# Causal mask of layer 0's transposed scores: PE's additive mask, or GpSimd zeroing the exponentials

## Chip, cores and metric

The kernel runs on one core of one Trainium2 chip. The metric is the device time of one launch in microseconds (us). The engines are PE (TensorE), DVE (VectorE), ACT (ScalarE), POOL (GpSimd) and SP (SyncE, which only issues DMAs here). PE's matmuls write PSUM; DVE and ACT read PSUM and SBUF; POOL reads and writes SBUF.

## Reference, cut to what matters

A two-layer transformer over 16 sequences of 256 tokens, width 128. The change lies in the attention of layer 0, with 16 heads of depth 8:

```python
scores = jnp.einsum('bshi,bthi->bsth', q, k)
mask = jnp.where(jnp.arange(s)[None, :] > jnp.arange(s)[:, None], -jnp.inf, 0.0)
scores = (scores + mask[None, :, :, None]) / math.sqrt(d)
weights = jax.nn.softmax(scores, axis=2)
wv = jnp.einsum('bsth,bthi->bshi', weights, v).reshape(b, s, d)
x = x + wv @ Wo + moe(xn)          # top-2 of 8 experts
```

After it come layer 1's retention attention and its feed-forward network over 8 experts.

## The kernel before

There are no engine-crossing barriers: each engine runs its own written-out program, and semaphores tie them together. Layer 0's attention works on 64 groups of four heads (`G0 = 64`; four groups make one sequence, `GPB0 = 4`). Every engine walks "slots" in step; slot n does parts of several groups. `run_slots` writes slots 0 to 15 out, then a loop body of 8 slots (16 to 23, one pass), then a `middle` (layer 0's experts), then 24 to 31 (one pass), a loop of three passes over 8 slots (32 to 55), and the last 8 slots written out. A loop of one pass has a constant counter, so `known(g)` holds in slots 0 to 31 and 56 to 63.

In slot n PE does, in this order: `scores(n+3)`, the query-by-key scores that only serve the row maximum (with a mask, L1547 and L1550, which stays); `turn_out(n-2)`, two transposes; `turn_max(n+2)`; `scores_t(n)`, the transposed scores (mask L1580 and L1583, then L1587 and L1590), with the negated maximum folded in as one more row of the contraction; in slots with n mod 4 = 2 `turn_heads`, with n mod 4 = 3 `attention_out`; then `weigh(n-1)`, probabilities times values: eight matmuls, four over the keys 0 to 127 (L1604) and four over the keys 128 to 255 (L1608). The eight `v_ring` columns of ones behind the values make the softmax denominator in the same matmuls.

`scores_t` has one buffer of three PSUM banks, so it waits for the exponential of the group before (`exp_done`). `probs` has two buffers. `weigh(g)` waits for `exp_done` of g, for `o_evac` of g-1 and for `wv_put` of g-1, which DVE's `divide(g-1)` sets.

DVE in slot n: `row_max_first(n+3)` (L1180), `divide(n-2)` (L1249, L1251), `row_max_second(n+3)` (L1184), and then what else falls in the slot. `scores(n+4)` waits for `max_done`, which `row_max_second(n+3)` sets, since the scores have a single buffer too. The other work of DVE in these slots: `count_ahead` and `pick_places` in slot 3 (L1113 to L1121), `index_in` in slot 4, eight `mark_rows` in slots 5 to 12 (L1137), `weigh_experts` in slot 10 (L1155 to L1157), `index_out` in slot 13, `add_attention` in each slot with n mod 4 = 3 (L1259), and in the loop of slots 32 to 55 `add_expert` in slots with n mod 4 = 2 and 3 (L1272, four instructions each that read two SBUF tiles) and `stats_of` in those with 3 (L1280).

ACT in slot n: `negate_max(n+2)`, the exponential of group n (L830), in some slots `put_heads0`, and `evacuate(n-1)` (L810).

POOL runs a loop of its own over sequences: it waits for `pv_done` of a sequence's last group and copies values of a later sequence into `v_ring` (`put_values`, L631). In between it makes `of_tile` (`mark_tiles`, L641 and L643), which PE's `find_slots` of slot 13 needs, gathers the tokens of the experts (`collect`, 16 indirect DMAs, L649, before `middle`) and scatters the experts' results (`give_back`, 16 indirect DMAs, L656, after it).

Of the kernel before, what the change touches and what calls it, by code (L numbers as in the profile page):

```python
# [40 lines left out]
RING = 8  # L41
PAIRS = RING // 2
# [13 lines left out]
def build(nc, a, out):  # L56
    ctx = ExitStack()
    with ctx:
# [169 lines left out]
        mrow_in = [sem(f"mrow_in{r}") for r in range(4)]  # L228
        st_done, exp_done, pv_done, o_evac = sem("st_done"), sem("exp_done"), sem("pv_done"), sem("o_evac")
# [48 lines left out]
        def run_slots(eng, total, slot, middle=None, peel=1, tail=0):  # L278

            for n in range(peel * RING):  # L280
                slot((0, n))
            last = total // RING - 1
            stretches = [(peel, last)] if middle is None else [(peel, MIDDLE), (MIDDLE, MIDDLE + 1), (MIDDLE + 1, last)]
            for k, (first, end) in enumerate(stretches):
                if k == 1:
                    middle()
                with eng.Fori(first, end) as i:
                    for r in range(RING):
                        slot((i, r), late=k == 2)
            for n in range(total - RING, total + tail):  # L290
                slot((0, n), late=True)

# [314 lines left out]
        def _(pool):  # L607
# [51 lines left out]
            for b in range(B - 2):  # L659
                pool.wait_ge(pv_done, (b + 1) * GPB0)  # L660
                put_values(b + 2, b % 2)
                if b == 0:
                    mark_tiles()
                if b == 2:
                    pool.wait_ge(indexed, 1)
                    wait_kept(pool, 1)
                if b in (2, 3):
                    collect((b - 2) * ST // 2, (b - 1) * ST // 2)
                if b == MIDDLE * RING // GPB0 - 1:
                    pool.wait_ge(cleared, CLEARS * 16)  # L670
                    for e in range(E):
                        give_back(e)
# [837 lines left out]
        def _(pe):  # L1510
# [61 lines left out]
            def scores_t(g):  # L1572
# [5 lines left out]
                else:  # L1578
                    pe.wait_ge(max_done, 2)
                nc.tensor.matmul(ps_st(0).rearrange("p (h k) -> p h k", h=GH), ident_h[:, :],  # L1580
                                 mask_kq[:, :].unsqueeze(1).broadcast_to([P, GH, P]), start=True, stop=False, skip_group_check=True)
                for c in (1, 2):
                    nc.tensor.matmul(ps_st(c).rearrange("p (h k) -> p h k", h=2)[:, :, 0:P], ident_h[:, :],  # L1583
                                     mask_kq[:, :].unsqueeze(1).broadcast_to([P, 2, P]), start=True, stop=False, skip_group_check=True)
                pe.wait_ge(mrow_in[r % 4], div(g, 4) * 16 + 16)
                for h in range(GH):
                    nc.tensor.matmul(ps_st(0)[:, h * P:(h + 1) * P], ks[:, h, P:S], qs[:, h, P:S],  # L1587
                                     start=False, stop=True, skip_group_check=True)
                for h in range(GH):
                    last = nc.tensor.matmul(ps_st(1 + h // 2)[:, h % 2 * S:(h % 2 + 1) * S], ks[:, h, 0:P], qs[:, h, :],  # L1590
                                            start=False, stop=True, skip_group_check=True)
                last.then_inc(st_done, 1)

            def weigh(g):

                k, u = at(g, GPB0), at(g, RING) // GPB0
                pe.wait_ge(exp_done, num(g) + 1)
# [5 lines left out]
                for h in range(GH):  # L1603
                    nc.tensor.matmul(ps_o[32 * h:32 * h + 2 * HD0, :], v_ring[:, u, 0, k * GH + h, :],  # L1604
                                     probs[:, at(g, 2), 1 + h // 2, h % 2 * S:(h % 2 + 1) * S],
                                     start=True, stop=False, skip_group_check=True)
                for h in range(GH):
# [362 lines left out]
```

## Time and profile before

| | us |
|---|---|
| median of 3 runs | 882.52 |
| lowest, highest | 881.43, 885.66 |
| the profiled execution's own time | 882.32 |
| its span in the profile | 880.5 |
| busy: PE, DVE, ACT, POOL | 771.6, 605.3, 430.7, 252.5 |

The profile is of one execution. Its span is 1.8 us shorter than the time of that same execution. Layer 0's attention takes the stretch from 66 to about 360 us, with the experts between 174 and 204 us.

### The profile page before, as it was taken

To read this page: it belongs to the slowest core of one execution; us is meant where nothing else is said; L and a number is where in the kernel's file an instruction comes from. 1 tells how busy PE (TensorE), PEld (TensorE's weight loads), DVE (VectorE), ACT (ScalarE), POOL (GpSimd) and SP (SyncE) were. 2 spreads that over 40 slices of the span, in tenths; PEclk is the share of its full clock that TensorE was granted. 3 is DMA by queue.
4 is the path that set the end of the run, shared out by engine and by line. 5 is a ranking of instruction groups with operands and counts; after the bars stand their busy time and mean duration, and the time that the engine had idled before them with its cause. 6 is when DMAs were issued, how large, how long until landed. Compare 5 with 4: busy or idle time off the path is not lost.

```text
span 880.5 us, 18284 instructions
## 1 busy us (share of the span) xinstructions
PE 771.6 (88%) x5940; PEld 599.9 (68%) x5940; DVE 605.3 (69%) x1203; ACT 430.7 (49%) x844; POOL 252.5 (29%) x256
## 2 busy tenths in 40 slices
PE   3658799999999998657758889999999999999997
PEld 2435577686676665546546658888888888888886
DVE  7885896655687776679846867666666666666665
ACT  2552445545555555567646654444444444444442
POOL 4350105204200000068458653312121212121211
PEclk9995999999999999689979989999999999999999
DMA  5974543302433342188998626111212121112100
GB/s 173 252 220 141 193 154 100 96 25 77 123 104 114 105 126 64 37 257 256 254 225 217 172 70 158 59 58 50 58 49 58 50 58 49 59 47 60 49 16 13
DMA packets 80167, 97.86 MB, mean 111 GB/s; under 512 B 8048, under 2 KB 55792, under 8 KB 80112
## 3 DMA queue, kind: packets, MB, share of 16 engines
q1 hardware_dynamic: 78368, 94.78, 37.7%
q0 software_dynamic: 1024, 2.10, 0.8%
q8 instruction: 32, 0.52, 0.3%
q10 hardware_dynamic: 720, 0.27, 0.1%
q14 instruction: 23, 0.19, 0.1%
HBM read 70.64 MB, written 22.15 MB: 105 GB/s over the span
## 4 chain that ended last, share of the span: by engine, by line
PE 62%; DVE 15%; issue 9%; POOL 5%; DMA 3%; ACT 3%; SPq 1%; DVEq 1%; POOLq 0%; ACTq 0%
PE ps L1733 20%; PE ps L1878 20%; DVE m L1184 5%; PE ps L1556 3%; DVE m L1180 3%; PE ps L1547 2%; PE ps L1604 2%; PE ps L1553 2%; PE ps L1550 1%; PE ps L1590 1%; DMA w_first<-in_w_first 1%; PE ps L1699 1%; POOL qk_p L625 1%; DMA qk_parts<-qk_p 1%; DVE qk_rest L1334 1%
## 5 line engine op out<-in xcount | busy, mean ns | idle before, releaser
L1441 DVE SCALAR_TENSOR_TENSOR f_l<-ps,f_h 128x512 fp32r<-128x512 f32 x256 | 176.0, 691 | 113.9 <-ACT f_h L923 112.7
L923 ACT ACTIVATE f_h<-ps 128x512 fp32r<-128x512 f32 x256 | 153.1, 598 | 196.6 <-PE ps L1733 196.6
L1733 PE MATMUL ps<-x_hl,w_h 128*128 (+1 forms) x512 | 201.1, 393 | 0.0
L748 POOL TENSOR_TENSOR acc<-acc,yt 128x512 f32<-128x512 f32 x55 | 70.9, 1289 | 250.8 <-DVE yt L1479 250.8
L830 ACT ACTIVATE probs<-ps 128x1536 f32<-128x1536 f32 x64 | 92.8, 1451 | 55.0 <-PE ps L1590 52.5
L1733 PEld LDWEIGHTS ps<-x_hl,w_h 128*128 128x128 f32 x512 | 96.7, 189 | 19.7
L1878 PE MATMUL ps<-f_h,w_l 128*128 128x512 f32 x256 | 100.2, 392 | 0.0
L1878 PE MATMUL ps<-f_l,w_h 128*128 128x512 f32 x256 | 100.2, 391 | 0.0
L1878 PE MATMUL ps<-f_h,w_h 128*128 128x512 f32 x256 | 100.1, 391 | 0.0
L1733 PE MATMUL ps<-x_hl,w_l 128*128 (+1 forms) x256 | 100.0, 391 | 0.0
L1180 DVE TENSOR_REDUCE m<-ps 128x4 f32<-128x512 f32 x64 | 44.2, 690 | 65.1 <-PE ps L1556 64.3
L1184 DVE TENSOR_REDUCE m<-ps 128x4 f32<-128x1024 f32 x64 | 77.7, 1214 | 0.0
L631 POOL COPY v_ring<-v_all 128x128 f32<-128x128 f32 x32 | 10.5, 357 | 201.5 <-PE ps L1608 201.5
L1878 PEld LDWEIGHTS ps<-f_l,w_h 128*128 128x128 f32 x256 | 48.4, 189 | 10.1
L1878 PEld LDWEIGHTS ps<-f_h,w_l 128*128 128x128 f32 x256 | 48.2, 188 | 10.0
L1878 PEld LDWEIGHTS ps<-f_h,w_h 128*128 128x128 f32 x256 | 48.2, 188 | 10.0
L1733 PEld LDWEIGHTS ps<-x_hl,w_l 128*128 128x128 f32 x256 | 48.3, 189 | 9.7
L804 ACT ACTIVATE m_neg<-ps 8x128 bf16<-8x128 f32 x64 | 17.0, 266 | 70.1 <-PE ps L1570 70.1
L1604 PE MATMUL ps<-probs,v_ring 128*16 128x256 f32 x512 | 40.5, 388 | 8.0 <-DVE wv_tok L1251 8.0
L1372 DVE TENSOR_TENSOR sc<-ps,upto 128x1024 f32<-128x1024 f32 x32 | 38.9, 1218 | 6.0 <-PE ps L1769 5.6
L1479 DVE SCALAR_TENSOR_TENSOR yt<-ps,b,gate_b 128x512 f32<-128x512 f32 x56 | 41.6, 743 | 1.4 <-PE ps L1878 1.4
L1556 PE MATMUL ps<-k_st,q_st 72*128 72x256 bf16 x256 | 40.7, 284 | 0.0
(228 smaller groups left out, 1492.7 us busy)
## 6 DMA issues: line engine op xcount, KB each, us to landing
gate_b<-gate_rows SPq DMA_DIRECT2D x64, 256.0 KB, 3.2
qk_parts<-qk_p SPq DMA_DIRECT2D x32, 384.0 KB, 3.3
k_st<-qk_parts SPq DMA_DIRECT2D x32, 288.0 KB
q_st<-qk_parts SPq DMA_DIRECT2D x96, 96.0 KB
q_st<-qk_parts SPq DMA_DIRECT2D x32, 192.0 KB, 4.2
k_st<-qk_parts SPq DMA_DIRECT2D x16, 384.0 KB, 5.0
y_tok<-zero SPq DMA_DIRECT2D x8, 512.0 KB, 3.0
w_raw<-in_w_e SPq DMA_DIRECT2D x16, 256.0 KB, 4.2
```

Of the source, the lines that this page charges most:

```text
L748: nc.gpsimd.tensor_tensor(acc[:, :], acc[:, :], yt[:, e % 2, :], ALU.add).then_inc(summed, 1)
L830: nc.scalar.activation(probs[:, at(g, 2), :, :], ps[:, 3:6, :], ACT.Exp, scale=float(D) ** -0.5)\
L923: nc.scalar.activation(r32(f_h[:, m % 4, :]), ps[:, m % 4, :], ACT.Relu).then_inc(f_hi, 1)
L1180: nc.vector.tensor_reduce(m8[:, at(g, 2), :, 0], ps[:, first, :].rearrange("p (h k) -> p h k", h=GH), AX.X, ALU.max)
L1184: nc.vector.tensor_reduce(m8[:, at(g, 2), :, 1], ps[:, first + 1:first + 3, :].rearrange("p c (h k) -> p (c h) k", h=2), AX.X, ALU.max).th ...
L1372: nc.vector.tensor_tensor(sc[:, u, 0:2, :].rearrange("p c (h t) -> p (c h) t", h=GH), ps[:, 3 * u:3 * u + 2, :].rearrange("p c (h t) -> p ...
L1441: nc.vector.scalar_tensor_tensor(out=r32(f_l[:, m % 4, :]), in0=ps[:, m % 4, :], scalar=0.0, in1=f_h[:, m % 4, :], op0=ALU.max, op1=ALU.su ...
L1479: nc.vector.scalar_tensor_tensor(out=acc[:, :] if e == 0 else yt[:, e % 2, :], in0=ps[:, 4 + e % 2, :], scalar=b2[:, e:e + 1], in1=gate_b[ ...
L1556: last = nc.tensor.matmul(dst(1 + h // 2)[:, h % 2 * S:(h % 2 + 1) * S], qs[0:R0, h, P:S], ks[0:R0, h, :], start=False, stop=True, skip_gr ...
L1604: nc.tensor.matmul(ps_o[32 * h:32 * h + 2 * HD0, :], v_ring[:, u, 0, k * GH + h, :], probs[:, at(g, 2), 1 + h // 2, h % 2 * S:(h % 2 + 1) ...
L1733: last = nc.tensor.matmul(dst, r32(lhs[i]), r32(rhs[j]), start=(k == 0), stop=(k == 2))
L1878: last = nc.tensor.matmul(ps[:, 4 + e % 2, :], r32(w[i]), r32(fs[:, m % 4, :]), start=(c == 0 and k == 0), stop=(c == FC - 1 and k == 2))
```

## The change

In groups 0 to 13 and 32 to 63 (46 of 64) PE issues no mask matmuls in `scores_t`; the products start the accumulation. ACT takes the exponential of all scores. POOL then sets the exponentials above the diagonal to zero with two `affine_select` instructions of 128 x 512 elements each: first the diagonal blocks of the keys 0 to 127 (`early_cut`), then those of the keys 128 to 255 (`late_cut`). `weigh` waits for `early_cut` ahead of its first four matmuls and for `late_cut` ahead of its last four. Groups 14 to 31 keep the mask matmuls (`by_table`). POOL's program becomes 64 written-out slots: its other work moves to fixed slots. `put_values` comes in slots 5, 9, 13 and so on behind a wait for the weighing two groups earlier, `mark_tiles` in slot 5, two gathers per slot in slots 14 to 21, two scatters per slot in slots 24 to 31, always behind the two selects of that slot where there are any.

```diff
--- before.py
+++ after.py
@@ -39,6 +39,8 @@
 MIDDLE = 3
 GPB0 = H0 // GH
 RING = 8
+COLLECTS = 14
+GIVES = MIDDLE * RING
 PAIRS = RING // 2
 R0 = 9 * HD0
 R1 = 8 * HD1
@@ -226,6 +228,7 @@
         stack_in = [sem(f"stack_in{r}") for r in range(PAIRS)]
         s_done, max_done, mtr_done, mneg_done = sem("s_done"), sem("max_done"), sem("mtr_done"), sem("mneg_done")
         mrow_in = [sem(f"mrow_in{r}") for r in range(4)]
+        early_cut, late_cut = sem("early_cut"), sem("late_cut")
         st_done, exp_done, pv_done, o_evac = sem("st_done"), sem("exp_done"), sem("pv_done"), sem("o_evac")
         o_turned, wv_put, wv_mm = sem("o_turned"), sem("wv_put"), sem("wv_mm")
         inverted = sem("inverted")
@@ -289,6 +292,14 @@
                         slot((i, r), late=k == 2)
             for n in range(total - RING, total + tail):
                 slot((0, n), late=True)
+
+        def by_table(g):
+
+            return known(g) and COLLECTS <= num(g) < GIVES + RING
+
+        def cut(g):
+
+            return num(g) + 1 - (0 if known(g) and num(g) < COLLECTS else GIVES + RING - COLLECTS)
 
         def half_ring(g, after):
 
@@ -656,20 +667,32 @@
                     pool.indirect_dma_start(out=y_tok, out_offset=bass.IndirectOffsetOnAxis(ap=tok_out[:, c:c + 1], axis=0),
                                             in_=y_sb[:, c, :], in_offset=None, bounds_check=2 * N - 1, oob_is_err=False).then_inc(y_out, 16)
 
-            for b in range(B - 2):
-                pool.wait_ge(pv_done, (b + 1) * GPB0)
-                put_values(b + 2, b % 2)
-                if b == 0:
+            def cut_off(tiles, done):
+
+                nc.gpsimd.affine_select(tiles, tiles, pattern=[[0, GH], [1, P]], compare_op=ALU.is_ge, fill=0.0, base=0, channel_multiplier=-1)\
+                  .then_inc(done, 1)
+
+            def slot(g, late=False):
+                if not by_table(g):
+                    pool.wait_ge(exp_done, num(g) + 1)
+                    cut_off(probs[:, at(g, 2), 1:3, :].rearrange("p c (h k) -> p (c h) k", h=2)[:, :, 0:P], early_cut)
+                    cut_off(probs[:, at(g, 2), 0, :].rearrange("p (h k) -> p h k", h=GH), late_cut)
+                if g[1] % GPB0 == 1 and past(g, GPB0 + 1) and within(plus(g, GPB0 - 1), G0):
+                    pool.wait_ge(pv_done, num(g) - 1)
+                    put_values(div(plus(g, GPB0 - 1), GPB0), (g[1] // GPB0 + 1) % 2)
+                if known(g) and num(g) == 5:
                     mark_tiles()
-                if b == 2:
+                if known(g) and num(g) == COLLECTS:
                     pool.wait_ge(indexed, 1)
                     wait_kept(pool, 1)
-                if b in (2, 3):
-                    collect((b - 2) * ST // 2, (b - 1) * ST // 2)
-                if b == MIDDLE * RING // GPB0 - 1:
+                if known(g) and COLLECTS <= num(g) < COLLECTS + ST // 2:
+                    collect(2 * (num(g) - COLLECTS), 2 * (num(g) - COLLECTS) + 2)
+                if known(g) and num(g) == GIVES:
                     pool.wait_ge(cleared, CLEARS * 16)
-                    for e in range(E):
-                        give_back(e)
+                if known(g) and GIVES <= num(g) < GIVES + E:
+                    give_back(num(g) - GIVES)
+            for n in range(G0):
+                slot((0, n))
 
 
             def last_parts(b, v):
@@ -1577,24 +1600,28 @@
                     pe.wait_ge(exp_done, num(g))
                 else:
                     pe.wait_ge(max_done, 2)
-                nc.tensor.matmul(ps_st(0).rearrange("p (h k) -> p h k", h=GH), ident_h[:, :],
-                                 mask_kq[:, :].unsqueeze(1).broadcast_to([P, GH, P]), start=True, stop=False, skip_group_check=True)
-                for c in (1, 2):
-                    nc.tensor.matmul(ps_st(c).rearrange("p (h k) -> p h k", h=2)[:, :, 0:P], ident_h[:, :],
-                                     mask_kq[:, :].unsqueeze(1).broadcast_to([P, 2, P]), start=True, stop=False, skip_group_check=True)
+                if by_table(g):
+                    nc.tensor.matmul(ps_st(0).rearrange("p (h k) -> p h k", h=GH), ident_h[:, :],
+                                     mask_kq[:, :].unsqueeze(1).broadcast_to([P, GH, P]), start=True, stop=False, skip_group_check=True)
+                    for c in (1, 2):
+                        nc.tensor.matmul(ps_st(c).rearrange("p (h k) -> p h k", h=2)[:, :, 0:P], ident_h[:, :],
+                                         mask_kq[:, :].unsqueeze(1).broadcast_to([P, 2, P]), start=True, stop=False, skip_group_check=True)
                 pe.wait_ge(mrow_in[r % 4], div(g, 4) * 16 + 16)
                 for h in range(GH):
                     nc.tensor.matmul(ps_st(0)[:, h * P:(h + 1) * P], ks[:, h, P:S], qs[:, h, P:S],
-                                     start=False, stop=True, skip_group_check=True)
+                                     start=not by_table(g), stop=True, skip_group_check=True)
                 for h in range(GH):
                     last = nc.tensor.matmul(ps_st(1 + h // 2)[:, h % 2 * S:(h % 2 + 1) * S], ks[:, h, 0:P], qs[:, h, :],
-                                            start=False, stop=True, skip_group_check=True)
+                                            start=not by_table(g), stop=True, skip_group_check=True)
                 last.then_inc(st_done, 1)
 
             def weigh(g):
 
                 k, u = at(g, GPB0), at(g, RING) // GPB0
-                pe.wait_ge(exp_done, num(g) + 1)
+                if by_table(g):
+                    pe.wait_ge(exp_done, num(g) + 1)
+                else:
+                    pe.wait_ge(early_cut, cut(g))
                 if k == 0:
                     pe.wait_ge(v_here, div(g, GPB0) + 1)
                 if past(g, 1):
@@ -1604,6 +1631,8 @@
                     nc.tensor.matmul(ps_o[32 * h:32 * h + 2 * HD0, :], v_ring[:, u, 0, k * GH + h, :],
                                      probs[:, at(g, 2), 1 + h // 2, h % 2 * S:(h % 2 + 1) * S],
                                      start=True, stop=False, skip_group_check=True)
+                if not by_table(g):
+                    pe.wait_ge(late_cut, cut(g))
                 for h in range(GH):
                     last = nc.tensor.matmul(ps_o[32 * h:32 * h + 2 * HD0, P:S], v_ring[:, u, 1, k * GH + h, :],
                                             probs[:, at(g, 2), 0, h * P:(h + 1) * P],
```

## Rows read from the trace of the kernel before

**Rows 1.** Page, then a stretch: length, busy PE, PEld, DVE, ACT, POOL, clock, DMA.
```profile
PE 771.6 (88%) x5940; PEld 599.9 (68%) x5940; DVE 605.3 (69%) x1203; ACT 430.7 (49%) x844; POOL 252.5 (29%) x256
...
235.00:340.00 105.00, 99.65 (x1166) 71.32 (x1159) 78.44 (x188) 57.18 (x90) 3.71 (x14) 1.00 0.36 110
```

**Rows 2.** Timeline of slot 25: start, duration, engine, line, operation [idle before <- releaser].
```profile
207.10 0.69 DVE L1180 TENSOR_REDUCE m<-ps 128x4 f32<-128x512 f32 x1 [1.44 <-PE ps L1556]
...
209.36 0.39 PE L1547 MATMUL ps<-mask_qk,ident_h 128*128 128x512 bf16 x1
```

**Rows 3.** The chain that ended last, slots 1 and 26: start, duration, piece.
```profile
84.34 0.43 PE ps L1583 x2
...
211.17 0.22 PE ps L1583 x2
```

**Rows 4.** Groups of POOL: by line, then single lines (ns minimum/median/maximum).
```profile
L748 POOL TENSOR_TENSOR acc<-acc,yt 128x512 f32<-128x512 f32 x55 | 70.9, 1289 | 250.8 <-DVE yt L1479 250.8
...
L615 POOL MEMSET zero<- 128x512 f32 x1 | 0.5, 528 | 0.0
...
L631 POOL COPY v_ring<-v_all x32: 281/293/1217, 65.1 to 328.1; 128x128 f32<-128x128 f32 x32
...
L685 POOL COPY v_ring<-v x11: 386/394/600, 422.1 to 494.8; 128x256 f32 x8, 128x256 f32<-128x256 f32 x3
```

**Rows 5.** Timeline, DVE and POOL at once, near 105, 118 and 478 us.
```profile
105.21 1.93 POOL L643 TENSOR_TENSOR of_tile<-in_tile,places 128x1024 bf16<-128x1024 bf16 x1
105.31 2.92 DVE L1137 TENSOR_TENSOR of_row<-r_s,places 128x1024 bf16<-128x1024 f32 x1
...
117.73 1.21 DVE L1137 TENSOR_TENSOR of_row<-r_s,places 128x1024 bf16<-128x1024 f32 x1
117.88 1.22 POOL L631 COPY v_ring<-v_all 128x128 f32<-128x128 f32 x1 [10.74 <-PE ps L1608]
...
477.69 1.27 POOL L694 TENSOR_TENSOR w_raw<-w_raw,w_first 128x512 f32<-128x512 f32 x1
478.13 1.11 DVE L1397 TENSOR_TENSOR x<-x,at_ring 128x256 f32 x1 [0.65 <-ACT at_ring L978]
478.92 0.92 POOL L735 TENSOR_TENSOR order<-order,p  x1
```

**Rows 6.** Timeline of slots 34 and 35, ACT and DVE.
```profile
241.75 1.45 ACT L830 ACTIVATE probs<-ps 128x1536 f32<-128x1536 f32 x1 [0.74 <-PE ps L1590]
242.44 1.13 DVE L1272 SCALAR_TENSOR_TENSOR x<-y_top,pick_p,x  x4
243.95 0.69 DVE L1180 TENSOR_REDUCE m<-ps 128x4 f32<-128x512 f32 x1 [0.38 <-PE ps L1556]
...
245.49 1.45 ACT L830 ACTIVATE probs<-ps 128x1536 f32<-128x1536 f32 x1 [0.83 <-PE ps L1590]
...
246.40 1.14 DVE L1272 SCALAR_TENSOR_TENSOR x<-y_more,pick_p,x  x4
...
248.47 0.68 DVE L1180 TENSOR_REDUCE m<-ps 128x4 f32<-128x512 f32 x1
```

**Rows 7.** Timeline of slots 3 and 10, ACT and DVE.
```profile
93.81 1.45 ACT L830 ACTIVATE probs<-ps 128x1536 f32<-128x1536 f32 x1 [0.83 <-PE ps L1590]
94.50 1.10 DVE L1113 TENSOR_TENSOR_SCAN r_a<-ones_t,r_a 128x32 f32<-128x32 f32 x8
...
124.25 1.45 ACT L830 ACTIVATE probs<-ps 128x1536 f32<-128x1536 f32 x1 [0.83 <-PE ps L1590]
...
125.75 1.22 DVE L1137 TENSOR_TENSOR of_row<-r_s,places 128x1024 bf16<-128x1024 f32 x1
```

**Rows 8.** The chain that ended last, slot 62.
```profile
346.75 0.39 ACT o_ring L810
...
347.19 0.44 PE ps L1664 x2
347.62 0.22 PE ps L1580
```

## The prediction

> **What bounds the kernel now.** I read the page's busy rows first, then the busy times of the stretch that the change touches, then the chain that ended last, and last the timeline slot by slot. PE is busy 88% of the span and 99.65 of 105 us between 235 and 340 us, DVE 78.44 [rows 1]: from this alone, taking work off PE looks like a gain of its whole length. The timeline says otherwise. In slot 25 `row_max_first` starts at 207.10 and the next group's scores start at 209.36, as `row_max_second` ends; DVE then waits again for those scores (1.44 us before it at the slot's start) [rows 2]. 2.26 us of DVE and some 1.3 us of scores make a closed loop of 3.56 us, since the scores have one buffer. PE's other work, the mask among it, fills the 2.26 us in which DVE works, and ends about when DVE does. So a quiet slot has two bounds almost level, and only the DVE loop stays when PE's part shrinks. In the slots 34, 35, 38, 39 and so on to 55, DVE also adds the experts' rows; those are longer, and there DVE alone decides: before `row_max_first` it idles 0.38 us in slot 35 and not at all in slot 36 [rows 6].
>
> **What is removed.** Three matmuls per group: 0.22 us for L1580 [rows 8] and 0.22 us for the two of L1583 [rows 3], 0.43 us together at full clock, over 46 groups 20 us of PE. At the half clock of slot 1 L1583 alone takes 0.43 us [rows 3], so 0.85 us. On the path lies little of it:
> - Slot 1 is a PE chain at half clock: 0.85 us less, of which a part is lost if the clock rises at the same moment as before; I take 0.6.
> - Slots in which PE ends later than DVE (those with `turn_heads` or `attention_out`): by comparing, slot by slot, the end of L1608 with that of L1184, I find 0.3 us in the early groups, 0.43 in slot 13 (where `find_slots` follows `scores_t`) and 0.3 over slots 32 to 60. Together 1.0.
> - Slots 61 to 63 have no scores left; the chain runs over the exponential, `evacuate` (0.39 us), `turn_out` (0.44), the mask and `scores_t` [rows 8]. Four masks of 0.43 lie on it, 1.7 us. In slot 60 the selects hold up DVE's `add_expert` (below) and with it the `divide` that the next weighing waits for; I leave 1.0.
> Removed from the path: 0.6 + 1.0 + 1.0 = 2.6 us. Elsewhere the mask's going only makes PE wait for DVE.
>
> **What is added on POOL.** Two `affine_select` of 128x512 f32 per group, one SBUF input. The trace has none. Bounds are the memset of 128x512, 0.53 us, which reads nothing, and the tensor_tensor of 128x512 with two inputs, 1.29 us. The nearest row is POOL's copy, also one input in and one out: 0.28 us at 128 columns and 0.39 at 256, so 0.21 more for another 256 columns: c = 0.60 us [rows 4]. The Trainium skill, GPSIMD Engine Reference, Elementwise — side-by-side cycle accounting, gives 769 ns for 512 elements in a tight loop unrolled four times; by it the sum below would be some 2.8 us more (0.34 us for a pair, about eight times).
>
> Is the latency hidden? Without the mask the exponential of slot n ends 0.43 us earlier, some 3.8 us after the slot's scores start, and POOL follows within 0.1. The selects end 1.2 us later, at 5.0; the first half of `weigh` comes in the next slot about 3.56 + 3.0 = 6.6, the second at 7.0. A pair up to 2.0 us long would be covered, and with 2 x 1.29 the second half still is. The wait costs nothing in ordinary slots.
>
> **Where it costs: DVE instructions with two SBUF inputs.** L1137 began 0.10 us after POOL's L643 and took 2.92 us in place of 1.21. A POOL copy that began 0.15 us behind an L1137 took 1.22 in place of 0.28. L1397 (0.42 us of work by its size) waited 1.11 us in all beside POOL's L694 and then went ahead of POOL's next instruction, which was stretched to 0.92 [rows 5]. So one of the two stands still for the other's whole instruction, a copy is enough, and they take turns. The Trainium skill, SBUF — State Buffer, Who interferes with whom, says the same of a DVE instruction with two SBUF inputs and a GpSimd one that reads SBUF, and that the first to issue holds the shared pair for its whole instruction; it speaks against this change, and the trace agrees with 2.92 against 1.21 us. The row maxima read PSUM and are free of it. `add_expert` reads two SBUF tiles.
> - Slot 34: the exponential ends at 243.20, without the mask at 242.77; the selects ask from 242.85. L1272 runs from 242.44 to 243.57 in four pieces, two of them are over by 243.0. By turns, both selects fall before the last piece: 2c = 1.20 later, less the 0.38 that DVE idles: 0.82 [rows 6].
> - Slot 35: the selects ask at 246.60 and end at 247.80; `add_expert` would start about 246.45 + 0.82 = 247.3, so it waits 0.5, and nothing is idle to take it up [rows 6].
> - So 1.3 us for each of six such pairs (slots 34 to 55): 7.8 us. In slots 39 and 47 DVE idles some 0.3 us at the loop's end, which takes up 0.6: 7.2 us.
> - Slot 3: the scans start at 94.50 and read two SBUF tiles; the exponential of group 3 ends at 95.26, less 0.43, so both selects fall into them: 1.2 us [rows 7].
> - Slots 10 and 11: exponential to 125.70 less 0.43; the selects, 125.35 to 126.6, hold up `weigh_experts`' last product and L1137, which in before ran 125.75 to 126.97: 0.9, and 0.2 in slot 11: 1.1 us [rows 7]. In the other slots with `mark_rows` DVE comes first and POOL waits, with time in hand.
>
> **What is moved.** `mark_tiles` (two of 1.9 us, the row at 105.21 [rows 5]) goes behind the selects of group 5. DVE's first `mark_rows` gains the 1.7 us that it now loses to it, but POOL is then busy from about 107 to 111 or 112, and the selects of group 6, whose weighing is due about 111.5, come after it, the second behind a further `mark_rows`: about 2.5 us late. Net 0.8 us slower. The gathers now end with slot 21's pair, after the weighing of group 19, some 166 us; `middle` starts at 175, so they stay hidden. The scatters end some 2 us later, near 229 us; SP wants them for slot 32 at 231. Both cost nothing; if the last were 3 us late, SP's maxima behind it have a slot in hand. `put_values` keeps its distance. The longer POOL program costs nothing that a row shows.
>
> **Sum.** -2.6 (masks) + 7.2 (experts' slots) + 1.2 (slot 3) + 1.1 (slots 10, 11) + 0.8 (`mark_tiles`) = +7.7 us. On the profiled execution's 882.32 us (its span 880.5 and 1.8 around it), 0.2 below the median, that is 890.0.
>
> **Rivals.**
> 1. Not slower: the selects don't hold DVE up in `add_expert`'s four pieces and the scans, because DVE's back-to-back instructions keep the port and POOL waits (as the copy at 117.88 did [rows 5]; against it the turn taken at 478.92). Then -2.6 - 0.7 (the tail's rest) + 0.8 = -2.5: 879.8. If group 6's selects are in time too, 877.3. It decides if POOL gets in at most once in a pair of slots.
> 2. Half: POOL gets in for one select only, the second finds DVE's pieces queued. Slot 34 then loses 0.2, slot 35 0.5, six times 4.2, less 0.6; slots 3 and 10 0.9; with 0.8 and -2.6 this is +2.7: 885.0.
> 3. The select costs 1.29 us as a two-input instruction [rows 4]: per pair of slots 2.58 - 0.38 + 0.5 = 2.7, six times 16.2; slots 3, 10 and 11 5.0; slot 6 2.5; the masks -2.2: +21.5, 903.8.
> 4. PE's clock. With 0.43 us less per slot PE is idle more, but in slots 35 and 36 it already waits on DVE and the granted clock stays 1.00 through 235 to 340 us [rows 1]. If it halved for some 20 us of layer 0, PE's part of a slot would double and some 15 us be lost: 905.
>
> **How the numbers follow.** Forecast (c from 0.53 to 0.8, by turns) 0.50; rival 1 0.20; rival 2 0.14; rival 3 0.11; rival 4 and others 0.05. The forecast's own range: with c 0.53 the sum is 1.1 us less, with 0.8 3.3 more, and the two small terms of slots 5 to 11 may miss by 1.5: 887 to 895. The range that is to hold 8 times in 10 reaches into rival 1 and part of rival 3: 879.5 to 900. A measurement of this kernel tells about 0.5%, 4.4 us, from no change: 878.1 to 886.9. Faster is the lower part of rival 1: 0.10. Same: the rest of rival 1, rival 2 and the forecast's lower edge: 0.29. Slower 0.61.
>
> **What would show it.** In the profile after: the select's mean, 0.6 us; L1272 in the loop stretched from 0.34 us to about 0.9 for one or two of its four pieces, beside a select; the slot pairs 34 and 35 1.3 us longer, quiet slots still 3.56; L1113 and slot 10's L1137 longer; L1604 waiting on a select in slot 7 alone; PE's busy time some 19 us less with the clock as now. I am wrong if L1272 stays at 0.34, or if quiet slots change their length, which would mean that the scores and row maxima are not the loop I take them for.

## The result: 1.5% slower, 12 us

| | before | changed |
|---|---|---|
| median of the runs | 882.0 us (881.43 to 885.66, 4 runs) | 894.13 us (892.71 to 901.76, 4 runs) |
| ratio, 95% interval | | 1.0146 [1.0083, 1.021] |
| profiled execution: time, span | 882.32, 880.5 us | 894.53, 892.8 us |
| granted clock from 235 to 340 us | 1.00 | 0.93 |

The forecast was 890.0 us. Ratios leave out one run of e3_neither, 888.82 us, which is over 1.5% above that kernel's fastest. The page of the changed kernel (its busy line and its selects, the last numbers before the idle time being total and mean) answers to [rows 1]:

```profile
PE 765.3 (86%) x5802; PEld 594.0 (67%) x5802; DVE 613.5 (69%) x1203; ACT 432.2 (48%) x844; POOL 311.6 (35%) x348
L672 POOL TENSOR_SCALAR_AFFINE_SELECT probs<-probs 128x512 f32<-128x512 f32 x92 | 60.3, 678 | 142.8 <-ACT probs L853 142.8
```

PE lost 138 matmuls, yet its busy time fell by 6.3 us only: part of what is left ran at half clock. The stretch of [rows 1] again, with two short ones inside it:

```profile
235.00:340.00 105.00, 87.56 (x983) 60.83 (x981) 78.37 (x170) 52.51 (x80) 32.80 (x60) 0.93 0.33 100
252.00:258.00 6.00, 4.15 (x47) 3.02 (x45) 4.15 (x12) 2.10 (x3) 1.51 (x3) 0.90 0.57 172
258.00:264.00 6.00, 6.00 (x43) 3.79 (x42) 2.28 (x5) 2.09 (x3) 1.69 (x4) 0.53 0.19 61
```

From 252 to 258 us PE is idle for 1.85 of 6 us; in the next 6 us its clock is 0.53, it is busy throughout, and DVE waits.

The timeline of slots 34 to 36 (changed kernel; L1295 is `add_expert`, L1203 `row_max_first`, L1631 `weigh`, L1611 `scores_t`) answers to [rows 6]:

```profile
247.11 1.88 DVE L1295 SCALAR_TENSOR_TENSOR x<-y_top,pick_p,x  x4
247.51 1.33 POOL L672 TENSOR_SCALAR_AFFINE_SELECT probs<-probs 128x512 f32<-128x512 f32 x2 [1.95 <-ACT probs L853]
249.18 0.69 DVE L1203 TENSOR_REDUCE m<-ps 128x4 f32<-128x512 f32 x1 [0.19 <-DVE x L1295]
...
251.07 1.22 POOL L672 TENSOR_SCALAR_AFFINE_SELECT probs<-probs 128x512 f32<-128x512 f32 x2 [2.22 <-ACT probs L853]
251.62 1.60 DVE L1295 SCALAR_TENSOR_TENSOR x<-y_more,pick_p,x  x4
...
255.35 0.62 PE L1631 MATMUL ps<-probs,v_ring 128*16 128x256 f32 x8 [1.66 <-DVE wv_tok L1274]
...
258.75 0.63 PE L1611 MATMUL ps<-q_st,k_st 73*128 73x128 bf16 x4
```

The four pieces of `add_expert` take 1.88 and 1.60 us in place of 1.13 and 1.14. In slot 34 both selects fall among them; in slot 35 the selects began 0.55 us before the first piece, which waits for the second of them. PE then waits 1.66 us ahead of the weighing in slot 36. In before that wait is 0.37 us:

```profile
249.67 0.62 PE L1604 MATMUL ps<-probs,v_ring 128*16 128x256 f32 x8 [0.37 <-DVE wv_tok L1251]
```

Of the 1.29 us more, 0.47 is DVE's lateness and 0.82 the work that PE no longer has: with the mask gone and no select (e3 below) the wait is 1.19 us. In slot 37, the one behind it, `scores_t` runs at half clock (0.63 us for four products; 0.39 in slot 35).

The same pieces grouped by line (ns minimum/median/maximum): with no select beside it a piece takes 0.34 us, with one at most 0.72 and 0.81.

```profile
L1295 DVE SCALAR_TENSOR_TENSOR x<-y_top,pick_p,x x32: 339/345/721, 247.1 to 369.7; - x24, 128x128 f32<-128x128 f32 x8
L1295 DVE SCALAR_TENSOR_TENSOR x<-y_more,pick_p,x x32: 336/340/812, 251.6 to 372.2; - x24, 128x128 f32<-128x128 f32 x8
```

Early in layer 0 (L1136 the scans, L652 and L654 the two parts of `mark_tiles`, L1160 `mark_rows`), to be held against [rows 5] and [rows 7]:

```profile
94.53 2.00 DVE L1136 TENSOR_TENSOR_SCAN r_a<-ones_t,r_a 128x32 f32<-128x32 f32 x8
94.93 1.27 POOL L672 TENSOR_SCALAR_AFFINE_SELECT probs<-probs 128x512 f32<-128x512 f32 x2 [1.96 <-ACT probs L853]
...
108.82 1.89 POOL L652 TENSOR_TENSOR of_tile<-in_tile,places 128x1024 bf16<-128x1024 bf16 x1
109.90 1.88 DVE L1160 TENSOR_TENSOR of_row<-r_s,places 128x1024 bf16<-128x1024 f32 x1
110.67 2.90 POOL L654 TENSOR_TENSOR of_tile<-in_tile,places 128x1024 bf16<-128x1024 bf16 x1
...
113.53 2.79 POOL L672 TENSOR_SCALAR_AFFINE_SELECT probs<-probs 128x512 f32<-128x512 f32 x3
114.21 0.62 PE L1631 MATMUL ps<-probs,v_ring 128*16 128x256 f32 x8 [1.39 <-POOL probs L672]
115.78 0.41 PE L1637 MATMUL ps<-probs,v_ring 128*16 128x128 f32 x8 [0.94 <-POOL probs L672]
```

The scans are 0.90 us longer beside two selects. Group 6's selects come only behind L654, and both halves of its weighing wait for them: 1.39 and 0.94 us.

**Where the 12 us lie.** In each profiled execution I take the end of `row_max_second` in every slot, less that of before; its step from slot to slot is what that slot lost. A loss of slot n's `add_expert` or scans shows as a step at n + 1. The pairs are the steps at 35, 36, 39, 40 and so on to 56. The last column goes from slot 60 to layer 1's first product. Microseconds; labels as in the experiments below.

| kernel | to 3 | 4 | 5-9 | 10-12 | 13-14 | 24-31 | pairs | rest of 32-59 | 60 | after 60 |
|---|---|---|---|---|---|---|---|---|---|---|
| changed | 0.04 | 0.89 | 3.20 | 1.05 | -0.46 | -0.03 | 6.07 | 5.06 | -0.38 | -2.20 |
| e1_no_pairs | 0.57 | 0.90 | 3.21 | 1.04 | -0.47 | -0.02 | 0.02 | -0.06 | -0.38 | -1.31 |
| e2_memset | 1.65 | -0.01 | 0.56 | 0.00 | -0.47 | -0.04 | -0.45 | 1.02 | -0.38 | -2.50 |
| e3_neither | 0.79 | -0.02 | -0.28 | -0.01 | -0.47 | 1.40 | -0.46 | 1.08 | -0.38 | -2.51 |
| e4_both | -0.44 | 0.62 | 3.27 | -0.01 | 0.01 | -0.02 | 2.24 | -0.01 | 0.01 | -0.76 |
| e5_wait | 1.28 | 0.88 | 3.21 | 1.06 | -0.46 | -0.02 | -0.45 | 1.07 | -0.38 | -2.32 |
| e6_tiles | 2.36 | 0.90 | -0.26 | 1.03 | -0.46 | -0.02 | 6.05 | 8.57 | -0.39 | -2.23 |
| e7_again | 1.23 | 0.91 | 0.96 | 1.04 | -0.46 | -0.02 | 6.08 | 2.51 | -0.39 | -1.90 |
| e8_unroll | 0.23 | 0.00 | 0.00 | 0.00 | 0.01 | -0.01 | -0.04 | 0.05 | 0.01 | -0.02 |
| e9_fix | -0.47 | 0.89 | -0.27 | 1.04 | -0.47 | 1.40 | -0.45 | 4.72 | -0.38 | -2.31 |
| e10_late | 0.94 | -0.01 | 0.01 | 0.01 | -0.44 | -0.01 | -0.46 | 2.55 | -0.37 | -2.00 |
| e11_few | 1.77 | 0.00 | 0.00 | 0.00 | -0.43 | -0.01 | 0.00 | -0.01 | 0.01 | -2.22 |
| e12_again | 2.29 | 0.61 | 0.96 | 1.04 | -0.46 | 1.41 | 6.06 | 5.43 | -0.38 | -1.81 |

For the changed kernel this sums to 13.2 us (0.02 lie in slots 15 to 23); its span is 12.3 longer. The column "rest of 32-59" holds only falls of the clock: single slots of 0.4 to 2 us amid steps of 0.00. So do the three entries of 1.40 or 1.41 in the column "24-31", and 1.94 us of the 3.20 in "5-9". One execution of each kernel is profiled, and not always a typical one: those of e4, e6, e9 and e12 were the slowest of their kernels, 3.2 to 4.5 us above the median.

### The profile page after: what moved, and what is told of

It reads as the page before. It is cut to its first block, busy times and chain, and to the rows that moved or that the text cites. A ratio compares the mean times of both kernels' runs of the same rounds, so it can differ in the third digit from the quotient of the medians.

```text
span 892.8 us, 18167 instructions
## 1 busy us (share of the span) xinstructions
PE 765.3 (86%) x5802; PEld 594.0 (67%) x5802; DVE 613.5 (69%) x1203; ACT 432.2 (48%) x844; POOL 311.6 (35%) x348
## 4 chain that ended last, share of the span: by engine, by line
PE 58%; DVE 16%; issue 10%; POOL 6%; DMA 4%; ACT 3%; SPq 1%; DVEq 1%; POOLq 0%; ACTq 0%
PE ps L1762 20%; PE ps L1907 20%; DVE m L1207 4%; DVE x L1295 2%; PE ps L1579 2%; DVE m L1203 2%; DMA qk_parts<-qk_p 2%; PE ps L1570 2%; PE ps L1631 2%; PE ps L1728 1%; POOL qk_p L636 1%; DMA w_first<-in_w_first 1%; PE ps L1576 1%; PE ps L1573 1%; PE ps L1614 1%
## 5 line engine op out<-in xcount | busy, mean ns | idle before, releaser
L672 POOL TENSOR_SCALAR_AFFINE_SELECT probs<-probs 128x512 f32<-128x512 f32 x92 | 60.3, 678 | 142.8 <-ACT probs L853 142.8
L1203 DVE TENSOR_REDUCE m<-ps 128x4 f32<-128x512 f32 x64 | 44.1, 689 | 72.0 <-PE ps L1579 70.1
L1631 PE MATMUL ps<-probs,v_ring 128*16 128x256 f32 x512 | 42.6, 405 | 23.9 <-DVE wv_tok L1274 22.2
L1579 PE MATMUL ps<-k_st,q_st 72*128 72x256 bf16 x256 | 43.1, 296 | 0.0
```

The lines of the kernel that those rows point to most:

```text
L672: nc.gpsimd.affine_select(tiles, tiles, pattern=[[0, GH], [1, P]], compare_op=ALU.is_ge, fill=0.0, base=0, channel_multiplier=-1)\
L1203: nc.vector.tensor_reduce(m8[:, at(g, 2), :, 0], ps[:, first, :].rearrange("p (h k) -> p h k", h=GH), AX.X, ALU.max)
L1579: last = nc.tensor.matmul(dst(1 + h // 2)[:, h % 2 * S:(h % 2 + 1) * S], qs[0:R0, h, P:S], ks[0:R0, h, :], start=False, stop=True, skip_gr ...
```

## The experiments

All times are medians, ratios against runs of before on the same chip. e1 to e4 ran beside 24 runs of before (881.87 us), e5 to e8 beside 19 (881.66), e9 to e12 beside 29 (882.01).

**e1_no_pairs: the pairs' groups keep the mask matmuls.** In the loop only groups of slots mod 4 = 0 and 1 are cut; 34 groups in all.

```diff
         def by_table(g):
-            return known(g) and COLLECTS <= num(g) < GIVES + RING
+            if known(g) and not 32 <= num(g) < 56:
+                return num(g) not in CUT_KNOWN      # 0..13, 56..63 are cut
+            return g[1] % RING not in CUT_LOOP      # [0, 1, 4, 5] are cut
```

> The changed kernel, but PE keeps its mask in the groups of slots n mod 4 = 2 and 3 of the loop (34, 35, 38, 39 to 54, 55), the slots in which DVE adds the experts' rows; 34 groups are cut by GpSimd. If the loss comes from selects that meet DVE's two-input instructions, those slots are as long as in the kernel before, PE waits for DVE no longer than there, and its clock stays full from slot 34 on: 11 us less than the changed kernel, 883. If the loss came from PE waiting for the selects or from having less to do, only half of it or less would go: 888 or more.

885.26 us (884.8 to 887.66, 5 runs), ratio 1.0052 [1.0027, 1.0077]. Its stretch from 235 to 340 us:

```profile
235.00:340.00 105.00, 94.05 (x1130) 67.43 (x1127) 79.23 (x191) 56.99 (x89) 20.41 (x42) 1.00 0.35 109
```

The steps of the pairs are gone, and so is every fall of the clock there. That is 8.9 of the 12.1 us by the medians; the kernel stays 2.3 us above the 883 expected. What is left is the early part, unchanged: 5.2 us in slots 4 to 12.

**e2_memset: the same bytes written, none read.** POOL writes ones where the select stood; the mask is left out of the output.

```diff
-                nc.gpsimd.affine_select(tiles, tiles, ..., fill=0.0, base=0, channel_multiplier=-1).then_inc(done, 1)
+                nc.gpsimd.memset(tiles, 1.0).then_inc(done, 1)
```

> The changed kernel with each affine_select replaced by a memset of 1.0 over the same elements: same places, waits and semaphores, the mask is left out, and GpSimd reads nothing. If the conflict is over reading SBUF (DVE's second input against GpSimd's input), DVE's add_expert takes 0.34 us per piece again and the loop is as before: 881 to 884. If waiting for GpSimd, or its writing, costs the time, it stays near the changed kernel, 890 to 894.

880.67 us (877.08 to 886.6, 10 runs), ratio 0.999 [0.9965, 1.0015]. Slot 34:

```profile
244.14 1.13 DVE L1300 SCALAR_TENSOR_TENSOR x<-y_top,pick_p,x  x4
244.53 0.99 POOL L678 MEMSET probs<- 128x512 f32 x2 [2.18 <-ACT probs L858]
```

At the same place, 0.39 us behind the first piece, two writes cost DVE nothing (1.13 us). It is the reading that collides. The Trainium skill, SBUF — State Buffer, Who interferes with whom, says so too: a DVE instruction with two SBUF inputs contends with a GpSimd one that reads SBUF, not with one that only writes it.

**e3_neither: no mask, no select** in the 46 groups (the mask is left out of the output).

```diff
-                if not by_table(g):
+                if False:
                     pool.wait_ge(exp_done, num(g) + 1)
                     cut_off(...)
```

`weigh` waits for the exponential alone.

> Neither mask nor select in the 46 groups (the mask is left out there), GpSimd's program unrolled as in the changed kernel, weigh waits for the exponential alone. It measures what the removed matmuls are worth. By the prediction 2.6 us: 879.7; by the trace of the changed kernel 0.45 in slot 13 and 2.2 in the tail: 879.6. If PE's lesser load itself made its clock fall, 884 or more.

879.45 us (874.52 to 888.82, 8 runs), ratio 0.9963 [0.9938, 0.9987]. Taking 20 us of PE's work away altogether gains 2.4 us by the medians, net of the falls of the clock. Its profile has two of them, 1.4 us at slots 24 and 25 and 1.1 at slot 41. The one at slot 41 needs no select: less work on PE, and the longer wait that it leaves (1.75 us in slot 40, 0.93 in before), are enough. The one at slot 24 can't be laid to the change, since groups 14 to 31 keep their mask: PE's waits over slots 20 to 24, the experts among them, add up to 3.72 or 3.73 us in all fourteen profiles, the longest 1.25 us, and the clock falls behind them in three (e3, e9, e12).

**e4_both: selects as in the change, and the mask matmuls in all groups.**

```diff
-                if by_table(g):
+                if True:
                     nc.tensor.matmul(ps_st(0)...   # mask
-                                     start=not by_table(g), stop=True, ...
+                                     start=False, stop=True, ...
```

> PE issues its mask in all groups and GpSimd selects in the 46 as well: the cost of the selects alone. The port conflicts of the changed kernel (6.1 us in the loop, 0.9 in slot 4, 1.1 in slots 10 and 11, and the of_tile order, about 1) give 891 to 892 if the clock holds, since PE idles less, and 897 or more if PE's waits for DVE still bring it to half.

884.51 us (883.15 to 887.8, 10 runs), ratio 1.0043 [1.0026, 1.0061]. I had expected 891 to 892, with the pairs' full 6.1 us. The timeline of slots 34 and 35:

```profile
245.87 1.13 DVE L1301 SCALAR_TENSOR_TENSOR x<-y_top,pick_p,x  x4
246.70 1.37 POOL L678 TENSOR_SCALAR_AFFINE_SELECT probs<-probs 128x512 f32<-128x512 f32 x2 [1.96 <-ACT probs L859]
...
249.83 1.51 DVE L1301 SCALAR_TENSOR_TENSOR x<-y_more,pick_p,x  x4
250.44 1.40 POOL L678 TENSOR_SCALAR_AFFINE_SELECT probs<-probs 128x512 f32<-128x512 f32 x2 [2.36 <-ACT probs L859]
```

The mask makes the exponential end 0.43 us later, so the selects ask 0.83 us behind the first piece instead of 0.40, and slot 34 loses nothing (1.13 us). In slot 35 they still meet (1.51 us). A pair costs 0.37 us in place of 1.01, and the clock stays at 1.00 from 235 to 340 us. So it is the work that the change takes off PE that brings the selects onto slot 34's pieces.

**e5_wait: in the pairs' slots the selects wait for `add_expert`.**

```diff
                     pool.wait_ge(exp_done, num(g) + 1)
+                    if 32 <= num(g) < 56 and g[1] % GPB0 >= 2:
+                        pool.wait_ge(x1_half, (num(g) - 32) // GPB0 * (NT // 4) + (g[1] % GPB0 - 1) * (NT // 8))
```

> The changed kernel, in which GpSimd waits ahead of its selects in the slots mod 4 = 2 and 3 of the loop until VectorE's four pieces of add_expert are through; the number of instructions and their work are the same. The port theory (the pieces and the selects cost each other about 0.7 us in each of two slots, and a PE kept waiting brings the half clock): the weighing then waits for late selects, but the pieces take 1.13 to 1.14 us again, slots 35, 36 and their like lose 0.1 us or nothing, the dips of the clock between 240 and 340 us are gone with them, and the kernel takes about 885, as the one without the pairs' selects did. The theory that the loss comes from PE doing less work there, or from the selects wherever they stand: 892 to 895, as the changed kernel, with the same dips.

884.0 us (881.71 to 886.0, 10 runs), ratio 1.0022 [1.0003, 1.0041]. Slots 34 to 36:

```profile
248.38 1.13 DVE L1303 SCALAR_TENSOR_TENSOR x<-y_top,pick_p,x  x4
249.65 1.22 POOL L678 TENSOR_SCALAR_AFFINE_SELECT probs<-probs 128x512 f32<-128x512 f32 x2 [2.82 <-DVE x L1303]
...
252.27 1.13 DVE L1303 SCALAR_TENSOR_TENSOR x<-y_more,pick_p,x  x4
253.54 1.22 POOL L678 TENSOR_SCALAR_AFFINE_SELECT probs<-probs 128x512 f32<-128x512 f32 x2 [2.67 <-DVE x L1303]
...
255.54 0.63 PE L1639 MATMUL ps<-probs,v_ring 128*16 128x256 f32 x8 [1.19 <-DVE wv_tok L1282]
```

The same 92 selects; in the pairs' slots they start 1.27 us behind the first piece, and not 0.40 behind or 0.55 ahead of it: the pieces take 1.13 us again, the selects 1.22 a pair, no weighing there waits for POOL, and ten of the twelve microseconds are gone. One fall of the clock is left (slot 41), as in e2 and e3.

**e6_tiles: `mark_tiles` in slot 4 of POOL's program.**

```diff
-                if known(g) and num(g) == 5:
+                if known(g) and num(g) == 4:
                     mark_tiles()
```

> The changed kernel with mark_tiles in slot 4 of GpSimd's program instead of slot 5. The theory that group 6's selects, and with them two weighings, came late because of_tile stood ahead of them: slots 8 and 9 lose no more than 0.5 us in place of 4.2 us, slot 6 loses its gain of 1.3 us, slot 7 stays within 0.5 us, and the layer 1 product begins about 2.5 to 3 us earlier: 891 to 892. The rival (slots 8 and 9 lose to the half clock and to selects anyway, wherever of_tile stands): 893.5 to 894.5, with the 4.2 us moved to slots 6 to 8.

892.52 us (891.07 to 896.53, 5 runs), ratio 1.012 [1.0092, 1.0148]:

```profile
106.63 1.89 POOL L658 TENSOR_TENSOR of_tile<-in_tile,places 128x1024 bf16<-128x1024 bf16 x1 [4.30 <-DVE in_tile L1159]
...
108.48 1.93 POOL L660 TENSOR_TENSOR of_tile<-in_tile,places 128x1024 bf16<-128x1024 bf16 x1
108.57 2.92 DVE L1166 TENSOR_TENSOR of_row<-r_s,places 128x1024 bf16<-128x1024 f32 x1
...
110.36 2.21 POOL L678 TENSOR_SCALAR_AFFINE_SELECT probs<-probs 128x512 f32<-128x512 f32 x2
```

Slots 5 to 9 go from 3.20 to -0.26 us. The first `mark_rows` is hit again (2.92 us, as in [rows 5]), but group 6's selects are in time. By the medians only 1.6 us came back, less than the two intervals can tell apart. This profile has 8.57 us of half clock between slots 32 and 59 and the changed kernel's 5.06, which is 3.5 us more and as much as slots 5 to 9 gave back; where the clock fell in the other executions no run shows.

**e7_again and e12_again: the mask also on PE in the loop's slots mod 4 = 0 and 1**, beside the selects; one kernel, run in two batches.

```diff
-                if by_table(g):
+                if has_mask(g):      # by_table(g) or (not known(g) and g[1] % GPB0 < 2)
                     nc.tensor.matmul(ps_st(0)...   # mask
```

> The changed kernel, in which TensorE multiplies the mask into the scores, beside the selects of GpSimd, in slots mod 4 = 0 and 1 of the loop alone (twelve groups): some 0.43 us of matmuls more in each quiet slot, nothing changed in the slots of the pairs. The theory that TensorE's idle time brings the half clock: the pairs lose 1.0 us each as before (6 us), the dips in slots 37, 38, 45 and 53 (5.1 us) are gone or nearly so: 889. The theory that the dips follow the waits in the pairs' slots alone, whatever TensorE does between them: 893 to 895. If the quiet slots have no room for the mask: 12 x 0.43 = 5 us more, 899.

> The same kernel as e7_again, once more beside the three others, since its dips of the clock differed from run to run there: the changed kernel, with TensorE multiplying the mask in the slots mod 4 = 0 and 1 of the loop too. The theory that its idle time brings the half clock: no more than two dips between 240 and 340 us in the profiled execution, mean clock 0.96 or more there, 889 to 890. The rival (the waits of the pairs alone bring them): three or more dips, clock 0.94 or less, 892 to 895.

892.11 us (888.65 to 896.03, 4 runs), ratio 1.0137 [1.0097, 1.0177]; the second time 890.92 (889.09 to 895.38, 6 runs), 1.0098 [1.0071, 1.0125]. Between slots 32 and 59 the first profile has two falls of the clock (2.5 us), the second three (5.4 us). From 240 to 340 us, the stretch that the second expectation names, each has two falls and a clock of 0.97, as the theory of PE's idle time had it; but the third fall of e12 comes at 343 us, in slots 57 and 58, and from 240 to 350 us its clock is 0.94. Both medians lie between what the two theories expect. The slots' 12 masks cost no time, and the pairs lose 6.1 us as before. So work for PE in the quiet slots does not do away with the falls. Whether it makes them rarer (5 of 12, against 7 of 12 in the changed kernel and e6) stays open, the more so as it also shortens the waits of slots 36, 44 and 52 from 1.66 to 1.22 us; e1, with masks in the 12 other slots of the loop, has no fall at all (but no selects there either).

**e8_unroll: all masks on PE, POOL's program unrolled.** `CUT_KNOWN` and `CUT_LOOP` are empty.

> The mask multiplied by TensorE in all 64 groups, as in the kernel before, with no selects, and GpSimd's program unrolled slot by slot as in the changed kernel (mark_tiles in slot 5, collect one pair of tiles a slot, give_back one part a slot). All theories, if unrolling costs nothing: 882 +- 1, every slot from 3 to 62 within 0.1 us, but for up to 1 us where mark_tiles or give_back stands elsewhere. If the order of GpSimd's steps is part of the loss: more than 883.5, with the loss in slots 5 to 11.

882.53 us (880.71 to 883.47, 10 runs), ratio 1.0 [0.9984, 1.0017], no step over 0.02 us from slot 4 on. Unrolling and the moved steps by themselves cost nothing; `mark_tiles` in slot 5 costs nothing where no selects stand before and behind it.

**e9_fix: e5 and e6 together.**

> The changed kernel with both repairs: GpSimd's selects in the loop's slots mod 4 = 2 and 3 wait until add_expert is through, and mark_tiles stands in slot 4. The number of instructions is the changed kernel's. The theory that the loss is made of the pairs (6.1 us), the half clock behind them (4 to 5 us) and group 6's late selects (3 us): 881 to 882, that is, no slower than the kernel before; slots 8, 9, 35 and 36 within 0.3 us of before, slot 4 still 0.9 us later, slots 11 and 12 still 1.05 us later, one dip of about 1 us near slot 41. The rival, that the repairs overlap in what they give back: 883.5 to 884.5, as with the waits alone.

881.76 us (877.67 to 885.0, 12 runs), ratio 0.9986 [0.9965, 1.0007]. With the same instructions in another order the kernel is as fast as before, so the two repairs give back the whole net loss. Not every cost is gone: slots 4 and 10 to 12 still lose 1.9 us, and this profile, the slowest of the twelve executions, has 6.1 us of half clock left (slots 24, 25, 41, 42, 49, 50, the first two without the change's doing), against gains of 3.9 us in the columns below zero from slot 5 on.

**e10_late: as e5, but no early groups** (cut: 13 and 32 to 63).

> Selects in groups 13 and 32 to 63 alone, with those of the loop's slots mod 4 = 2 and 3 waiting until add_expert is through; the 13 early groups keep the mask multiplied by TensorE, as before. The theory that the early part loses 5 us to slots 4, 6 to 9, 11 and 12 only through the early groups' selects: slots 3 to 13 within 0.3 us of before (the 0.45 us of slot 14 gained), one dip of 1 us near slot 41, 0.38 us gained at slot 60 and about 2.2 us by layer 1's first product: 879.5 to 880.5. The rival (the tail's gain is not there once the groups stand where they did before): 882 to 883.

879.67 us (876.77 to 884.9, 12 runs), ratio 0.9985 [0.9961, 1.0008]. Slots 4 to 12 are within 0.02 us of before, as expected. The fall behind slot 40 cost 2.5 us in its profile, where I had expected one of 1. By its interval it can't be told from before.

**e11_few: selects in five groups alone, 13 and 60 to 63.**

```diff
+CUT_KNOWN = [13, 60, 61, 62, 63]
+CUT_LOOP = []
```

> Selects in groups 13 and 60 to 63 alone, the five whose exponentials TensorE waits for with nothing else to do; all others as before. The theory that the mask's matmuls are worth their time only there: 0.45 us gained at slot 14, 0.38 at slot 60, about 2 more by layer 1's first product, clock 1.00 from 240 to 340 us: 879 to 880, faster than both kernels by 0.2 to 0.4 per cent. The rival (the tail's gain is VectorE's and GpSimd's, not the mask's): 881.5 to 882.

879.81 us (877.97 to 880.97, 12 runs), ratio 0.9971 [0.9955, 0.9986]: faster than both kernels, by 0.3% and, by the medians, 1.6%; the first is small, but its interval excludes 1. From 235 to 340 us:

```profile
235.00:340.00 105.00, 99.63 (x1164) 71.21 (x1166) 79.33 (x190) 56.57 (x90) 3.70 (x14) 1.00 0.37 111
```

Five groups bring 0.43 and 2.22 us, all that the 46 gain but 0.4 at slot 60, some 0.3 in slots 5 to 9, and 0.45 in the pairs' slots where no select meets `add_expert` (e2, e3, e5). The 0.38 expected at slot 60 did not come: by PE's order it would be group 59's mask, which is not cut here.

## Why the prediction was right in direction, and 4 us short

- **The quiet slot as a closed loop of DVE and scores.** Right. The unpaired slots of 32 to 59 without a fall of the clock keep their length within 0.02 us without the mask, and e3 gains only 2.4 us from 20 us of PE's work.
- **The select's price, 0.60 us.** Right: a pair alone takes 1.22 us, 0.61 each; the mean of 0.68 includes waits. Rival 3 (1.29 us) is out. The figure of the Trainium skill (GPSIMD Engine Reference, Elementwise — side-by-side cycle accounting) that I had weighed beside it, 769 ns for a loop over 512 elements, does not show in this row.
- **Two SBUF inputs against a reading POOL instruction, by turns.** Right as to what collides: e2 and e5 change only what POOL reads or when, e4 shifts when, and the loss follows. Rival 1 is out with them. Rival 2, in which one select alone gets in, is out by the profile: in slot 34 the third and the fourth piece are both stretched, to 0.72 and 0.71 us, each beside a select of its own. Too strong was that one stands still for the other's whole instruction, as the next point has it.
- **The pairs, 7.2 us.** Mis-sized: 6.1. Slot 34's pieces grew by 0.75 us, not by 1.20. The longest piece takes 0.72 us where the shortest takes 0.34, so each of two selects cost about 0.38, not its whole 0.61. Slot 35's 0.46 is the 0.5 forecast. DVE's idle time took up 0.19 of the 0.38, since it still waits 0.19 us before `row_max_first`. The 0.6 us that the loop's ends were to absorb did not appear; slots 39 and 47 lose 0.45 like the other second slots of a pair.
- **Slot 3, 1.2 us; slots 10 and 11, 1.1.** 0.89 and 1.05. The second sum was met by some luck: 0.65 us in slot 10 where I had 0.9, and 0.40 in slot 11 where I had 0.2.
- **`mark_tiles`, 0.8 us.** The mechanism was right and the sum was not: 3.2. The first `mark_rows` gained 1.28 us (1.7 forecast), group 6's selects cost 2.27 (2.5), but the PE that had waited for them then ran at half clock (`scores_t` at 118.21 takes 0.63 us), another 1.94 us in slot 9, and L654 met DVE's next `mark_rows` (2.90 us). "L1604 waiting on a select in slot 7 alone" held.
- **The masks, -2.6 us.** -3.0 to -3.3 in place: slot 13's 0.46 and slot 60's 0.38 as worked out, 0.28 in the early slots (e3, e6, e9), 2.2 in the tail where I had allowed 1.0. Not all of the 2.2 is the mask. When the last exponential of layer 0 ends, the changed kernel has gained 1.56 us since slot 60, e2 and e3 1.74, the four masks of [rows 8]; so the selects took 0.18 of it and not 0.7, and the full 1.7 was the better number. The other 0.6 us is the clock, which in before falls to half ahead of the last products of layer 0: e4, with every mask in place, gains 0.76 us there too, and e1, with the changed kernel's tail, only 1.31 in all. Slot 1's 0.6 can't be seen: that column goes from -0.44 to 1.77 us in kernels that have the masks there, and from -0.47 to 2.36 in those that don't.
- **Rival 4, the clock, at 5 in 100.** This is the step that failed. I argued that PE waits in slots 35 and 36 anyway and the clock stays 1.00. But before's clock stayed full behind waits of 0.36 to 0.93 us, and the change made them 1.65 to 2.22. In slot 36 the wait went from 0.37 to 1.66 us, 0.82 of it by the masks' going and 0.47 by DVE's lateness. The fall was not one of 20 us, as that rival had it, but three short ones of 1.2 to 2.6 us, 5.1 us in all (8.6 in e6's profile).

By terms: masks 0.4 us better (with the 0.6 of the clock in the tail counted among them), pairs 1.1 better, slots 3, 10 and 11 0.4 better, `mark_tiles` 2.4 worse (1.9 of it half clock), the clock later 5.1 worse: 5.5 us more than the forecast's +7.7, which is the 13.2 at layer 1's first product.

## What to carry to other kernels

When an engine's work is moved off a loop that another engine bounds, the gain is only what lay on the path, here 2.4 of 20 us by the medians; look for the few places where it did (five groups of 46) and change those alone. Before giving work to GpSimd, lay its instructions in time against VectorE's instructions with two SBUF inputs; where they meet, a wait that makes GpSimd second can cost nothing (e5). A longer wait of TensorE can be paid twice, once as the wait and once as the clock that falls behind it, and both taking its work away and making its partner late lengthen the wait. So an argument that the clock is safe must compare the length of its waits before and after.

## What the runs showed of the hardware

In the loop of slots 32 to 55 the granted clock fell where TensorE had waited longest. Its wait for DVE ahead of the weighing in slots 36, 40, 44, 48, 52 and 56, with the falls that followed within two slots:

| kernels | waits, us | falls |
|---|---|---|
| before, e8, e11 | 0.37 0.93 0.36 0.68 0.36 0.37 | 0 of 18 |
| e4 | 0.74 1.31 0.74 1.05 0.74 0.74 | 0 of 6 |
| e1 | 0.80 1.36 0.80 1.11 0.80 0.80 | 0 of 6 |
| e2, e3, e5, e9, e10 | 1.19 1.75 1.19 1.50 1.19 1.19 | 6 of 30, five after the 1.75 and one after the 1.50 |
| e7, e12 | 1.23 1.79 1.22 1.53 1.22 1.66 | 5 of 12 |
| changed, e6 | 1.66 2.22 1.66 1.97 1.65 1.65 | 7 of 12 |

(Waits of the first kernel of each line; the others agree within 0.02 us but for one beside a fall, 1.59.) A fall costs 1.0 to 3.4 us and does not come in every execution: in the changed kernel it followed the 1.66 us of slot 36 and not the 2.22 us of slot 40. The length of the wait counts by itself: the kernels of the fourth line have the same PE instructions in this loop as those of the last, and in slots 36, 44, 52 and 56 no fall followed their twenty waits of 1.19 us, while six followed the other two kernels' eight waits of 1.59 to 1.66. What else decides it stays open. Nor is a long wait needed everywhere: the falls at slot 24 in e3, e9 and e12 came behind waits of at most 1.25 us, which the eleven other profiles have too, without a fall. Over a kernel's executions the time goes with the granted clock: e3's run from 874.52 us at 0.972 to 888.82 at 0.940, e11's, all at 0.962 to 0.967, from 877.97 to 880.97. The intervals of e7 and e12 overlap the changed kernel's, so that time alone can't tell them apart. The Trainium skill, TensorE: Matmul & The Clock Gate, A second HAM failure mode, tells of another kernel whose clock went to and fro because TensorE paused often and briefly between groups of matmuls; the rows of the table agree in kind, at pauses of 1.5 to 2.2 us.

Whether the early loss of slots 5 to 9 needs the same luck is open too. It was 3.2 us in the changed kernel, e1 and e5, but 0.96 in e7 and e12, whose program is the same there. In those two the second part of `mark_tiles` took 1.93 us and not 2.90, since it began 0.12 and 0.64 us ahead of `mark_rows`, and 0.77 us behind it in the changed kernel: of the two contending instructions, the one that began first kept its time.
